# Relational and node layers: strips of counts kept unturned, and the second layer's row steps spaced wider

## The diff under test

Strips stay as counted, destination first. ScalarE's four turning instructions for each strip go; the strip is stored straight from the count buffer, and its clearing waits for that store and for the degrees. TensorE's degree products read their weights with a stride of 20 half-precision values. In the node layers both engines convert with that stride, ScalarE 7 of 20 tiles and VectorE 13 (10 and 10 before), and TensorE's turn of the tile before stands behind 7 products and ahead of 13. In the second relational layer the root, norm, turn and gate come 3, 6, 10 and 13 steps after a tile is left (1, 3, 6 and 9 before), and the store of rows 7 (4 before). Places are read in batches of 4, not 8.

```diff
-TURNS = 4
-READ = 8
+READ = 4
+OURS = 7 * P
...
-                then += [("turned", tile_at(left_at, t - 6)), ("gate", tile_at(left_at, t - 9))]
-            b = strip_at(t, 8)
+                then += [("turned", tile_at(left_at, t - 10)), ("gate", tile_at(left_at, t - 13))]
+            b = strip_at(t, 4)
...
                 def store_strip(b):
                     n = b - strips_here[0]
-                    sp.wait_ge(strip_turned, TURNS * (n + 1))
-                    sp.dma_start(self.tab_counts[b], turned_strip).then_inc(strip_stored[n % 2], 16)
+                    strip_done(sp, b)
+                    sp.dma_start(self.tab_counts[b], strip_cells(b, 0, P)).then_inc(strip_stored[n % 2], 16)
...
                     if b in strips_here:
-                        sp.wait_ge(strip_turned, TURNS * (b - strips_here[0] + 1))
+                        n = b - strips_here[0]
+                        sp.wait_ge(strip_stored[n % 2], 16 * (n // 2 + 1))
+                        sp.wait_ge(misc_full, nth["degree", b] + 1)
...
-                    b = tile_at(left_at, t - 4)
+                    b = tile_at(left_at, t - 7)
                     if b is not None and not first:
                         store_rows(b)
...
-                    b = strip_at(t, 7)
+                    b = strip_at(t, 1)
                     if b in strips_here:
                         store_strip(b)
-                    b = strip_at(t, 8)
+                    b = strip_at(t, 9)
                     if b in strips_cleared:
                         clear_strip(b)
...
-                def turn_strip(b, k):
-                    n = b - strips_here[0]
-                    if k == 0:
-                        strip_done(act, b)
-                    if k == 0 and n:
-                        act.wait_ge(strip_stored[(n - 1) % 2], 16 * ((n - 1) // 2 + 1))
-                        act.wait_ge(misc_full, nth["degree", b - 1] + 1)
-                    cells = strip_cells(b, 0, P).rearrange("p (d g) -> p g d", g=TILES)
-                    to = turned_strip.rearrange("p (g d) -> p g d", g=TILES)
-                    part = slice(k * TILES // TURNS, (k + 1) * TILES // TURNS)
-                    nc.scalar.activation(to[:, part, :], cells[:, part, :], ACT.Copy).then_inc(strip_turned, 1)
-
...
-                    b = tile_at(left_at, t - 1)
+                    b = tile_at(left_at, t - (1 if first else 3))
                     if b is not None:
                         relu(b) if first else row_root(b)
-                    for k in range(TURNS):
-                        b = strip_at(t, 2 + k)
-                        if b in strips_here:
-                            turn_strip(b, k)
...
-                    b = tile_at(left_at, t - 3)
+                    b = tile_at(left_at, t - 6)
                     if b is not None and not first:
                         row_norm(b)
...
                 def degrees(b):
-                    pe.wait_ge(strip_turned, TURNS * (b - strips_here[0] + 1))
-                    cells = turned_strip.rearrange("p (g d) -> p g d", g=TILES)
+                    strip_done(pe, b)
+                    cells = strip_cells(b, 0, P).rearrange("p (d g) -> p g d", g=TILES)
...
                     # node layers, ScalarE
-                    nc.scalar.activation(self.blocks[b % 2][:, 0:half], strip[:, 0:half], ACT.Copy).then_inc(blocks_first, 1)
+                    to = self.blocks[b % 2][:, 0:OURS].rearrange("p (g d) -> p g d", d=P)
+                    nc.scalar.activation(to, strip.rearrange("p (d g) -> p g d", g=TILES)[:, 0:OURS // P, :], ACT.Copy).then_inc(blocks_first, 1)
                     # node layers, VectorE
-                    v.tensor_copy(self.blocks[b % 2][:, half:NPAD], strip[:, half:NPAD]).then_inc(blocks_last, 1)
+                    to = self.blocks[b % 2][:, OURS:NPAD].rearrange("p (g d) -> p g d", d=P)
+                    v.tensor_copy(to, strip.rearrange("p (d g) -> p g d", g=TILES)[:, OURS // P:TILES, :]).then_inc(blocks_last, 1)
...
-                        dense(b, range(0, TILES // 2))
+                        dense(b, range(0, OURS // P))
                         if b:
                             turn(b - 1)
-                        dense(b, range(TILES // 2, TILES))
+                        dense(b, range(OURS // P, TILES))
```

## The computation

```python
# stage 1: two relational layers, 40,000 edges, 8 edge types
def _rgcn_layer(x, W, self_w, b, src, dst, edge_type, num_nodes):
    xW = jnp.einsum('ni,rio->rno', x, W)
    msg = xW[edge_type, src]
    agg = segment_sum(msg, dst, num_segments=num_nodes)
    return agg + x @ self_w + b
x = x + rgcn(relu(rgcn(layernorm(x), W1, ...)), W2, ...)
# stage 2: mixture of 8 experts, top 2, relu
x = x + ffn0(layernorm(x))
# stage 3: three node layers on the same edges, then a projection
deg = segment_sum(ones, dst) + 1;  norm = rsqrt(deg)[src] * rsqrt(deg)[dst]
def _gcn_layer(h_in, W, b):
    h = h_in @ W
    return segment_sum(h[src] * norm, dst) + h / deg + b
h = layernorm(x)
for k in 1, 2, 3: h = relu(_gcn_layer(h, Wk, bk))      # widths 256, 256, 128
x = x + h @ Wp + bp
# stage 4: mixture of 8 experts, top 2, gelu
x = x + ffn1(layernorm(x))
```

## Baseline

| what | before |
|---|---|
| median of 3 runs | 2147.84 us |
| profiled execution | 2146.78 us |
| its span | 2145.0 us |
| TensorE matmul busy | 1808.3 us (84%) |
| VectorE busy | 1296.3 us (60%) |
| ScalarE busy | 868.7 us (40%) |
| GpSimd busy | 885.6 us (41%) |

### One profiled run, no edit

How to read it: one execution, slowest core, us unless ns; L and a number is a source line. 1 busy time by engine, 2 the same in 40 slices (tenths; PEclk the granted TensorE clock), 3 DMA queues, 4 the chain that set the end, 5 groups by cost and what they waited for, 6 DMA issues and landing times. The chain is left out here.

```text
span 2145.0 us, 35334 instructions
## 1 busy us (share of the span) xinstructions
PE 1808.3 (84%) x10587; PEld 1566.4 (73%) x10587; DVE 1296.3 (60%) x3415; ACT 868.7 (40%) x1936; POOL 885.6 (41%) x860
## 2 busy tenths in 40 slices
PE   3888889868878788855999997599898946999997
PEld 2777777757777677744888886488687845888886
DVE  5676776625665566535666664655455655777774
ACT  4554665434454444310333332445444420333332
POOL 5777777737777776201334332300000001333332
PEclk8899999987888898875999999799999956999998
DMA  5888888867888787538463422567576486224262
GB/s 185 297 286 300 293 299 290 300 235 240 270 262 266 256 268 241 196 130 358 126 202 60 131 40 25 169 221 249 201 252 219 141 317 252 41 40 131 40 215 26
DMA packets 212736, 432.83 MB, mean 202 GB/s; under 512 B 25780, under 2 KB 123936, under 8 KB 208416
## 3 DMA queue, kind: packets, MB, share of 16 engines
q1 hardware_dynamic: 161848, 320.83, 41.6%
q0 software_dynamic: 48096, 106.74, 20.1%
q10 hardware_dynamic: 2568, 2.56, 0.4%
HBM read 256.77 MB, written 113.77 MB: 173 GB/s over the span
## 5 line engine op out<-in xcount | busy, mean ns | idle before, releaser
L1524 PEld LDWEIGHTS ps<-slots,rows 128*128 128x128 f32 x2504 | 378.2, 212 | 135.3 <-issue 66.5
L1524 PE MATMUL ps<-slots,rows 128*128 128x96 f32 x2504 | 401.0, 294 | 78.3 <-DMA rows<-tab_x,gidx_node 27.8
L1392 DVE TENSOR_TENSOR sums<-sums,ps 128x192 f32 x626 | 220.2, 352 | 298.2 <-PE ps L1524 278.7
L1556 PE MATMUL ps<-fixed,sums 128*128 128x256 f32 x1280 | 382.1, 423 | 0.4 <-DVE sums L1397 0.4
L1189 POOL DMA_INDIRECT rows<-tab_h,gidx_node x311 | 302.2, 972 | 115.4 <-issue 86.6
L1189 POOL DMA_INDIRECT rows<-tab_x,gidx_node x305 | 300.4, 985 | 95.8 <-issue 87.5
L2464 ACT ACTIVATE x_all<-ps 128x512 f32<-128x512 f32 x188 | 113.2, 602 | 457.8 <-PE ps L2367 457.8
L2348 PE MATMUL ps<-ring,halves 128*128 x1128 | 289.9, 407 | 7.1 <-DVE halves L2415 3.6
L2379 PE MATMUL ps<-ring,halves 128*128 x752 | 282.5, 409 | 4.0 <-DVE halves L2420 4.0
L1556 PEld LDWEIGHTS ps<-fixed,sums 128*128 128x128 f32 x1280 | 242.6, 212 | 20.9 <-DVE sums L1397 0.6
L2009 PE MATMUL ps<-node_rows,blocks 128*128 128x512 f32 (+1 forms) x1200 | 256.7, 364 | 0.5 <-ACT blocks L1891 0.5
(11 more groups left out here) (253 smaller groups left out, 2716.7 us busy)
## 6 DMA issues: line engine op xcount, KB each, us to landing
ring<-split_weights SPq DMA_DIRECT2D x16, 4096.0 KB, 14.8
split_weights<-fixed SPq DMA_DIRECT2D x176, 256.0 KB
sums<-fixed SPq DMA_DIRECT2D x80, 560.0 KB, 4.7
slots<-tab_counts SPq DMA_DIRECT2D x40, 640.0 KB, 4.1
fixed<-in_ffn_units SPq DMA_DIRECT2D x88, 256.0 KB, 3.9
split_weights<-weight_pieces SPq DMA_DIRECT2D x80, 256.0 KB, 2.5
fixed<-fixed SPq DMA_DIRECT2D x19, 700.0 KB, 7.7
tab_counts<-scratch SPq DMA_DIRECT2D x20, 640.0 KB, 5.5
```

Source lines behind the costliest of these rows:

```text
L1392: v.tensor_tensor(to, to, sums_bank(t).rearrange("p (s w) -> p s w", w=WIN), ALU.add).then_inc(added, 1)
L1524: last = t_.matmul(sums_bank(t)[:, k * SLOTW:(k + 1) * SLOTW], rows[:, s * D + k * P:s * D + (k + 1) * P], self.onehots[:, h * SLOTW:(h + ...
L1556: last = t_.matmul(to, lhs, weights[:, at:at + D], start=(n == 0), stop=(n == PRODUCTS - 1))
```

## On the chip

New time over old: 1.0154, so slower.

The change made the kernel slower: 2179.43 us (median of 4 runs, 2178.18 to 2186.73) against 2148.09 us, ratio 1.0154 with a 95% interval from 1.0128 to 1.0181. The profiled execution spans 2176.4 us, 31.4 us more than before.

The account below looks back on a forecast made before the run. TensorE was taken to pace the second relational layer, capped by gathers, and VectorE's conversion to bind the third node layer. Gains of 35 and 6 us less a 16 us loss made 25 us gained: 2122 us, range 2094 to 2150.

Parts of the forecast that it names:

- 1.9 us for VectorE's 1664 strided elements: Node layers: VectorE's strided conversion of 1664 elements was estimated at 1.9 us, where 0.82 us stood.
- 1.8 us for ScalarE's strided copy: Node layers: ScalarE's strided copy of 896 elements was estimated at 1.8 us; 640 had taken 1340 ns.
- every microsecond of conversion is a microsecond of the tile: Third node layer: conversion lies on the chain ending in TensorE's wait for VectorE, some 0.9 us for each of 18 tiles.
- the two wide layers lose nothing: Two wide node layers: about 1 us of VectorE slack per tile and the earlier turn leave no loss.
- 16 us forecast for the node layers: Third node layer: loss of 18 tiles times some 0.9 us of longer conversion, 16 us.
- a conversion of 3 us that binds all tiles: Node layers: VectorE's conversion takes 3 us, not 1.9, and binds all 58 tiles, giving 2175 us; slower had chance 0.17.
- 30 us of TensorE's idle time: Second relational layer: delayed steps remove 30 us of TensorE's 37.9 us idle before the turn of the normed row.
- some 20 us of slow products: Second relational layer: weight products run slower after each TensorE stop; avoiding the stops saves some 20 us.
- 35 us: Second relational layer: gain counted after the gathers' cap and the degree products' strided weight loads, 35 us.
- the gathers would cap it: Second relational layer: 311 gathers take 302.2 us plus 86.6 us of issue, waiting only 22.9 us for TensorE.
- 6 us: ScalarE's dropped turning, 103.7 us: counted as a 6 us gain, since ScalarE is not the bottleneck.

## Review

### Why the prediction was wrong

**The main cause.** Strips left destination first hold the counts of one source tile 20 places apart, so the conversions of the node layers read with a stride. The kernel became slower by 31 us because VectorE's conversion of 13 such tiles took 3.27 us, where 10 tiles in stored order had taken 0.82 us, and that conversion stands in the chain that TensorE waits for in all three node layers. The stride made an element about twice as dear, and the odd number of tiles twice as dear again. The node layers lost 80.5 us, while the later steps of the second relational layer won 47 us. With the stride taken from VectorE alone the node layers went from 398.1 back to 322.8 us; with it taken from ScalarE alone the kernel stayed at 2181.49 us.

**The step that failed is one term.** The forecast took 1.9 us for VectorE's 1664 strided elements, some 1.1 ns an element, an estimate with no strided row of VectorE behind it; they took 3.27 us. (Its 1.8 us for ScalarE's strided copy was right: 1.88 us.) The stride alone does cost about what was assumed. Reckoned between two lengths of one form, a further strided element cost 0.98 ns in an even number of tiles (643 ns for 512 elements, 1396 ns for 1280) and a contiguous one 0.52 ns (818 ns for 1280, 1019 ns for 1664). What was not seen is a second factor of two: with an odd number of tiles a further strided element cost 1.87 ns (872 ns for 384, 3269 ns for 1664). The odd number costs its factor without the stride too. Three rows of 128 with gaps between them but no stride took 548 ns for 384 elements, two such rows 289 ns for 256; less some 150 ns, an estimate of what the contiguous pair leaves for a length of nothing, that is 1.04 and 0.54 ns an element. One tile more or less on VectorE decided it: with 7 and 13 the kernel took 2179.43 us, with 8 and 12 2114.81 us, with 10 and 10 2114.58 us.

The Trainium skill, "VectorE: DVE Perf Modes", section "What auto-detection actually checks", says that an operation with one input reads through both ports, two elements at a time, only if the outermost dimensions of source and destination are both even or equal. The runs agree: the strided source is 13 rows of 128 while the destination is one contiguous stretch, and 13 tiles cost 3.27 us where 12 cost 1.64 us. No run here gave the destination 13 separate rows as well, so the page's "or equal" was not tried.

**Where it stood on the chain.** The forecast said that in the third node layer every microsecond of conversion is a microsecond of the tile, and that held: in the tiles read, the conversion grew by 2.34 us (0.82 to 3.16) and the tile by 2.34 us (3.26 to 5.60). With 10 and 10 tiles the conversion took 1.4 us and the node layers 330.4 us. The forecast also said that the two wide layers lose nothing, since VectorE stood idle about 1 us in each tile. With conversions of 1.4 and 1.64 us these tiles kept their 5.7 to 5.8 us; with 3.27 us, 2.45 us more than before, the tiles of the first wide layer grew by 0.90 us and those of the second by 0.56 us. So 1.5 to 1.9 us were hidden, and the rest was paid in each of 40 tiles. That is how 16 us forecast for the node layers became 80.5 us. By the forecast's own figures the 16 us should have been 19: 1.9 less 0.82 is 1.08 us a tile, not 0.9.

**What was right, and what was luck.** The forecast named this outcome as the most likely way to the other side, a conversion of 3 us that binds all tiles, with 2175 us, and gave slower a chance of 0.17. The named duration was close to the measured 3.27 us, but no reason was given for it, and that 2175 lies near 2179.43 us is partly luck: 58 tiles at 1.1 us more than the 1.9 us assumed are 64 us on 2122, that is 2186 us, and the tiles did not lose alike. No row of the trace before priced a strided conversion on VectorE, and the only strided row, ScalarE's 1340 ns for 640 elements, said 2 ns an element, which gives 3.5 us for 1664. A range of time that reached to that price would have held the result.

**The gain.** For the second relational layer the forecast counted 30 us of TensorE's idle time and some 20 us of slow products, and cut this to 35 us because the gathers would cap it; for the turning that ScalarE no longer does it counted 6 us. With the later steps alone the kernel took 2101.95 us, TensorE's wait at the normed rows fell from 37.9 to 4.4 us, and the node layers started 47.3 us earlier, which is more than the wait gave back. In the kernel with the whole change the layer's mean granted clock also rose, from 0.84 to 0.89, and its 2,369 products were busy for 372.6 us where 2,367 had taken 385.4 us: 13 us that fit the rest. So the cap was set too low. The stretch of the gathers itself became only 12 us shorter (410.7 to 399.0 us), and TensorE's wait for gathered rows rose from 16.1 to 29.4 us; but the last product on gathered rows started 45 us after the last gather before, and 13 us after it in the changed kernel, and there the rest was won.

The rest of the change ahead of the node layers is worth about 1 us, not 6: ScalarE's 103.7 us of turning were off the path. Unturned strips did not pay for themselves: the kernel that has them, with tiles split 10 and 10, took 2114.58 us, 12.6 us more than the kernel that has the later steps alone and still turns its strips.

**Left open.** The missing turning, the smaller batches of places and the degree products' strided weight loads (164 ns each for 98) were not run apart; together they move the start of the node layers by 1.2 us, within the scatter of the runs. Nor were the four delays of the later steps: ScalarE's wait in front of the root fell too, from 127.3 to 3.5 us, and its share of the 47 us is not known.

### What to carry to other kernels

A copy or conversion on VectorE has two prices to look up, the stride of its innermost elements and the number of rows that it runs over. Before a split is balanced by element counts, time one instruction of each shape, an odd and an even number of rows among them. When an engine has "about 1 us of slack" and gets a longer instruction, work out at which duration the slack is gone, and ask whether the unpriced instruction can pass it: up to there it costs nothing, beyond it each tile pays. A fixed delay of a few steps between dependent engines cost nothing measurable here and won 47 us: place it where other products already fill the time.

### What the runs showed of the hardware

VectorE converted 12 strided tiles in 1.64 us and 13 in 3.27 us, and 4 in 643 ns and 3 in 872 ns. An odd count of rows about doubled the price of a further element, with the stride (0.98 to 1.87 ns) and, by the estimate above, without it (0.54 to 1.04 ns). On ScalarE the number of rows made no such difference: 7 strided tiles took 1.88 us, 8 took 2.17 us, 10 took 2.64 us, about 2.1 ns an element each time, against 0.94 us for 7 tiles in stored order. With elements 40 bytes apart both engines paid about a factor of two. The Trainium skill, "SBUF — State Buffer", section "Door 1: The DMA port swizzle", says that successive accesses pay when each falls into another line of 16 bytes. The runs agree that such a stride costs; the section gives no factor to compare with.
